# The last layer norm of a four-layer graph network: three blocks on GpSimd, and a root in two halves

## What was changed

In the last pair GpSimd normalises blocks 0 to 2 of slot 0 after slot 0's root, and VectorE only block 3, after slot 1's statistics. VectorE goes from slot 1's pre-activation to slot 1's residual. Its second half's residual now stands ahead of the first half's statistics. GpSimd makes slot 1's roots in two calls of two blocks each, and VectorE normalises slot 1 in two halves, each after its own root. The stores wait for counters to match.

```diff
         act_sel, dve_sel = once("first_q_stacked"), once("first_k_stacked")
         diag_made = once("diagonals_made")
         last_sum = once("last_first_graph_softplus_added")
-        last_rows = once("last_output_rows_made")
+        last_rows = [once(f"last_output_rows{s}_made") for s in SLOTS]
+        last_block = once("last_block_of_slot_0_made")
+        last_var, last_rstd = once("last_variances_made"), once("last_rstd_made")
         last_stored = once("last_output_rows_stored")
         squares_summed = once("bias_squares_summed")
         v1_whole = w_up[2][1][:, :, :].bitcast(F32)
...
 
                 for s in SLOTS:
                     for h in range(2):
-                        sp.wait_ge(last_rows, NB * s + 2 * h + 2)
+                        if (s, h) == (0, 1):
+                            sp.wait_ge(last_block, 1)
+                        sp.wait_ge(last_rows[s], 2 * h + 2 - (1 if (s, h) == (0, 1) else 0))
                         sp.dma_start(out_v[present[s]][:, 2 * h:2 * h + 2, :], XN[s][:, 2 * h:2 * h + 2, :]
                                      ).then_inc(last_stored, 16)
 
...
                     else:
                         total.then_inc(last_sum, 1)
 
-                def normalise_last(s, rows):
-
-                    dve.wait_ge(*pool_rstd.at(PAIRS, (4, s)))
+                def normalise_last(s, rows, made):
+
                     for b in rows:
                         dve.tensor_scalar(XN[s][:, b, :], PA[s][:, b, :], MV[s][:, b, 0:1], RSTD[s][:, b:b + 1],
-                                          ALU.subtract, ALU.mult).then_inc(last_rows, 1)
+                                          ALU.subtract, ALU.mult).then_inc(made, 1)
 
                 def keep_gram():
 
...
                         y_lo(it, 1, 3)
                         statistics(it, 4, 0)
                         pre_activation(it, 1)
-                        normalise_last(0, range(NB))
-                        for part in range(2):
-                            residual(it, 1, part)
-                            add_log(it, 1, part)
-                            statistics(it, 4, 1, range(2 * part, 2 * part + 2))
-                        normalise_last(1, range(NB))
+                        residual(it, 1, 0)
+                        add_log(it, 1, 0)
+                        residual(it, 1, 1)
+                        statistics(it, 4, 1, range(NB // 2))
+                        add_log(it, 1, 1)
+                        statistics(it, 4, 1, range(NB // 2, NB))
+                        dve.wait_ge(*pool_rstd.at(PAIRS, (4, 0)))
+                        normalise_last(0, range(NB - 1, NB), last_block)
+                        for h in range(2):
+                            dve.wait_ge(last_rstd, h + 1)
+                            normalise_last(1, range(2 * h, 2 * h + 2), last_rows[1])
 
             @block.gpsimd
             def _(pool):
...
                     for b in range(NB):
                         pool.tensor_scalar(XN[s][:, b, :], PA[s][:, b, :], MV[s][:, b, 0:1], RSTD[s][:, b:b + 1],
                                            ALU.subtract, ALU.mult).then_inc(*pool_out.step((s, b)))
+
+                def last_of_slot_0():
+
+                    pool.wait_ge(*pool_rstd.at(PAIRS, (4, 0)))
+                    for b in range(NB - 1):
+                        pool.tensor_scalar(XN[0][:, b, :], PA[0][:, b, :], MV[0][:, b, 0:1], RSTD[0][:, b:b + 1],
+                                           ALU.subtract, ALU.mult).then_inc(last_rows[0], 1)
+
+                def last_inverse(h):
+
+                    rows = slice(2 * h, 2 * h + 2)
+                    pool.wait_ge(*dve_aggr.at(PAIRS, (4, 1, 2 * h + 1)))
+                    pool.tensor_scalar(VE[1][:, rows], MV[1][:, rows, 1], LN_EPS, None, ALU.add).then_inc(last_var, 1)
+                    pool.wait_ge(last_var, h + 1)
+                    pool.tensor_tensor(RSTD[1][:, rows], VE[1][:, rows], neg_half[:, rows], ALU.pow).then_inc(last_rstd, 1)
 
                 pool.memset(ident[:, :], 0.0).then_inc(consts_made, 1)
                 pool.wait_ge(consts_made, 1)
...
                         bias(it, 0, 1)
                     else:
                         rstd(it, 4, 0)
-                        rstd(it, 4, 1)
+                        last_of_slot_0()
+                        for h in range(2):
+                            last_inverse(h)
 
 
 _SPLIT = ('x', 'adj', 'x_turned', 'adj_turned')
```

## What the kernel has to compute

```python
def _layernorm(x, axis=-1, eps=1e-5):
    m = jnp.mean(x, axis=axis, keepdims=True)
    v = jnp.var(x, axis=axis, keepdims=True)
    return (x - m) / jnp.sqrt(v + eps)
...
    neighbor = jnp.einsum('bij,bjf->bif', L, xn)
    pre = xn @ W_self + neighbor @ W_neigh
    return jax.nn.softplus(pre)
...
x = _layernorm(x + _L3_gnn_ref(x, adj, ...), axis=-1)
```

## Baseline

| | before |
|---|---|
| time, median of 3 | 472.74 us |
| the profiled execution, its own time | 474.95 us |
| its slowest core's span (the page) | 472.8 us |
| spans of the 8 cores | 465.2 to 472.8 us |
| busy: TensorE, VectorE, ScalarE, GpSimd | 93%, 73%, 63%, 26% |
| the last instruction of TensorE | 460.2 us |
| the last instruction of VectorE | 470.1 us |
| stores of the last pair | 4 x 256 KB |

### Profiler output for the unedited kernel

How to read it: one execution, slowest core, us unless ns; L and a number is a source line. 1 busy time by engine, 2 the same in 40 slices (tenths; PEclk the granted TensorE clock), 3 DMA queues, 4 the chain that set the end, 5 groups by cost and what they waited for, 6 DMA issues and landing times.

```text
span 472.8 us, 8406 instructions; the slowest of 8 cores (465.2 to 472.8 us)
## 1 busy us (share of the span) xinstructions
PE 441.7 (93%) x2978; PEld 363.8 (77%) x2978; DVE 347.3 (73%) x841; ACT 295.9 (63%) x621; POOL 123.7 (26%) x127
## 2 busy tenths in 40 slices
PE   7789999989999999999998899999999999999980
PEld 7577777767889877989887667777788976989770
DVE  5788889985668555587865998998565755577866
ACT  3458989884845228447564998997484336446552
POOL 1000400022744272020429360000368350010211
PEclk9798999999999999999998999999999999999995
DMA  7589768969900200005198697910700000000002
GB/s 174 173 206 305 211 170 224 228 147 304 334 2 1 68 0 1 0 2 202 19 244 212 150 207 227 259 67 2 231 16 1 0 1 0 1 1 1 1 0 89
DMA packets 29800, 52.98 MB, mean 112 GB/s; under 512 B 2032, under 2 KB 12400, under 8 KB 29680
## 3 DMA queue, kind: packets, MB, share of 16 engines
q1 hardware_dynamic: 29760, 52.45, 40.6%
HBM read 41.96 MB, written 14.68 MB: 120 GB/s over the span
## 4 chain that ended last, share of the span: by engine, by line
PE 80%; ACT 7%; DVE 6%; issue 4%; DMA 2%; SPq 0%; POOLq 0%; DVEq 0%; POOL 0%; ACTq 0%
PE bank L799 15%; PE bank L776 12%; PE bank L950 10%; PE bank L939 7%; PE bank L983 6%; PE bank L755 6%; PE bank L698 4%; PE bank L758 3%; PE bank L724 3%; PE bank L739 3%; PE bank L857 2%; PE bank L871 2%; PE bank L821 2%; DMA pT<-in_x_turned 2%; ACT probs L1210 2%
## 5 line engine op out<-in xcount | busy, mean ns | idle before, releaser
L1210 ACT ACTIVATE probs<-masked,nmax 128x512 f32<-128x512 f32 x128 | 91.9, 723 | 20.3 <-DVE nmax L1572 20.3
L1572 DVE CUSTOM_DVE_ANT_0 masked<-bank,mask 128x512 f32<-128x512 f32 x128 | 84.8, 680 | 11.9 <-PE bank L939 10.8
L950 PE MATMUL bank<-ident,probs 128*128 128x128 f32 x512 | 77.2, 275 | 2.8 <-ACT probs L1210 1.8
L950 PEld LDWEIGHTS bank<-ident,probs 128*128 128x128 f32 x512 | 62.4, 141 | 16.8 <-issue 5.3
L939 PE MATMUL bank<-stk 128*128 128x512 f32 x128 | 60.3, 477 | 4.8 <-DVE nmax L1572 2.4
L1454 DVE TENSOR_TENSOR hid_lo<-hid_z_cat,hid_hi 128x512 fp32r<-128x512 f32 x32 | 22.7, 710 | 32.0 <-ACT hid_z_cat L1115 31.7
L1202 ACT ACTIVATE pT<-bank 128x512 f32<-128x512 f32 x72 | 42.1, 590 | 2.8 <-PE bank L950 2.8
L1107 ACT ACTIVATE hid_hi<-hid_z_cat,vectors 128x512 fp32r<-128x512 f32 x32 | 23.1, 722 | 32.7 <-PE bank L799 32.0
L776 PE MATMUL bank<-stk,v_hi 128*128 128x512 f32 x128 | 41.4, 404 | 0.0
L1789 POOL COPY rexp<-rr 128x256 f32<-128x256 f32 x16 | 6.4, 401 | 127.3 <-DVE rr L1602 127.3
L1594 DVE COPY pT<-bank 128x512 f32<-128x512 f32 x56 | 38.3, 685 | 1.0 <-PE bank L950 1.0
(11 more groups left out here) (180 smaller groups left out, 1087.7 us busy)
## 6 DMA issues: line engine op xcount, KB each, us to landing
stk<-qk_parts SPq DMA_DIRECT2D x56, 256.0 KB, 6.4
qk_parts<-adjT_raw SPq DMA_DIRECT2D x8, 512.0 KB, 3.3
adjT_raw<-in_adj_turned SPq DMA_DIRECT2D x4, 1024.0 KB, 10.6
v_lo<-whole_V SPq DMA_DIRECT2D x4, 1024.0 KB, 10.5
qk_parts<-pT SPq DMA_DIRECT2D x6, 512.0 KB, 6.6
probs<-in_adj SPq DMA_DIRECT2D x2, 1024.0 KB, 13.7
pT<-in_adj SPq DMA_DIRECT2D x2, 1024.0 KB, 14.3
res<-in_x SPq DMA_DIRECT2D x4, 512.0 KB, 10.2
```

Source lines behind the costliest of these rows:

```text
L950: last = pe.transpose(bank[:, k * P:(k + 1) * P], PR[:, t % PROBS, k * P:(k + 1) * P], ident[:, :])
L1210: act.activation(PR[:, i % PROBS, :], SM[:, i % MASKED, :], ACT.Exp, scale=-1.0, bias=NMAX[:, i % MASKED:i % MASKED + 1], accum_out=RS[:, ...
L1572: dve.tensor_tensor_reduce(SM[:, i % MASKED, :], banks[4 + i % SCORE_BANKS][:, :], MASK[s][:, b, :], -float(HD) ** -0.5, 3.0e38, ALU.add, ...
```

## On the chip

About level: a run takes 0.44% less time than it did.

The kernel with the change took 470.89 us (median of 20 runs, 469.40 to 473.96), the kernel before 472.94 us in the same comparison (20 runs). The ratio is 0.9956, with a 95% interval of 0.9941 to 0.9972: 2.1 us faster, between 1.3 and 2.8 us (runs in which a whole die ran at a lower clock are left out of the ratio).

What follows compares the result with a forecast made beforehand. The bound was taken to be one VectorE and GpSimd chain after TensorE's last product. Three terms end VectorE 2.4 us earlier; less what the stores give back, 472.7 - 2.3 = 470.4 us, 8 in 10 between 469.5 and 471.7.

Steps and rivals of the forecast that it cites:

- Slot 0's 1.37 us leave VectorE's path: VectorE's tail: normalising four blocks of slot 0 no longer precedes slot 1's statistics, which should end near 465.8, not 467.23.
- A root of two columns takes 0.7 us: GpSimd's last root: two columns instead of four, estimated at 0.7 us against 1.04 us, 0.35 us less.
- Only two blocks stand behind the last root: VectorE's end: two blocks of slot 1 follow the last root, 0.69 us less; the other blocks fit in front.
- GpSimd's three blocks take 1.22 us each: GpSimd after slot 0's root at 460.47: three blocks end near 464.2, about when slot 1's first-half statistics are ready, costing nothing.
- the same blocks took 1222 to 1239 ns in the first pair: GpSimd's blocks in the first pair: their 1222 to 1239 ns each was the reason to expect no stretching.
- The way to be slower: GpSimd's blocks take twice 1.22 us beside VectorE, both half roots queue behind 467.9, kernel near 473.2 us; slower: chance 0.03.
- The closer stores: End of the kernel: three stores following each other at 0.7 us may give back 0.1 to 0.2 us.
- its own end of 467.6: VectorE's last instruction in the tail: should end near 467.6 instead of 470.08, 2.4 us earlier.

## Review

### Why the prediction was right, and where it was not

The main cause of the measured 2.1 us (ratio 0.9956, 0.9941 to 0.9972) is a shorter tail after TensorE's last product. From slot 1's last pre-activation to VectorE's last instruction the kernel before needs 8.92 us on every core. The changed one needs 6.68 us on five cores of its profile (the short form) and 7.46 us on three (the long form). With only slot 0's blocks moved to GpSimd, and VectorE's new order, the tail is 7.64 us (7.39 us on the one core with the long form); with only the root in two halves it is 8.03 us. The prediction forecast 2.3 us less, 470.4 us, and 470.89 us was measured.

The two forms differ in what a collision does. In the tail GpSimd's three blocks run beside VectorE's residuals (max(z, 0) + x) and its sums with the logarithm, which read both inputs from SBUF. In the long form VectorE keeps its usual durations and GpSimd is held up: its blocks take 5.12 us. In the short form GpSimd's blocks take 4.15 us, and VectorE loses 0.26 us.

- **Slot 0's 1.37 us leave VectorE's path, and slot 1's statistics end near 465.8, which is 4.64 us after the pre-activation.** Right in the main. They end 4.47 us after it in the long form and 4.72 us in the short one, against 6.07 us before. But 1.37 us is not the whole of it: slot 1's first residual begins 1.28 us earlier (0.08 us ahead of the pre-activation's end, before it was 1.20 us behind it). Another 0.32 us comes from the stretch between that residual's start and the last statistics, 4.55 us against 4.87 us, where of VectorE's work only the order is new. The prediction's sum has no term for the order, and no run put the order back alone.
- **A root of two columns takes 0.7 us.** Right: 0.72 to 0.73 us, against 1.04 us for four. The way to it was longer than added up: from the end of the last statistics to the start of the last two blocks it took 1.23 us, not 1.06 us, as the sum with epsilon took 0.28 us and not 0.23 us, and the steps between the instructions were longer too.
- **Only two blocks stand behind the last root.** Right: 0.73 us for the two. VectorE, done with the first half, stands 0.28 us until the last root is there; the prediction had the two meet.
- **GpSimd's three blocks take 1.22 us each and are done when slot 1's first half is ready, so they cost nothing.** This is the step that failed. They took 4.15 us on five cores and 5.12 us on three, not 3.66. In the long form GpSimd comes to the first half's root only 4.5 us after the pre-activation, when the last statistics are finished too, and both half roots queue up: VectorE idles 0.94 us and then 0.28 us. That costs 1.04 us of the tail. In the short form the cost is 0.26 us, and it falls on VectorE itself, whose statistics end at 4.72 us and not at 4.46 us. Both costs are measured against a kernel in which VectorE's residuals and sums read one input from PSUM and the waits and sizes are the same: there the blocks took 1.22 to 1.24 us on all eight cores and the tail 6.42 us.
- **The reason given for it, that the same blocks took 1222 to 1239 ns in the first pair.** That was read on one core, the slowest, where VectorE's instructions beside the blocks took at least one input from PSUM. On each of the seven other cores of the same profile one of the eight blocks took 1.88 to 2.00 us beside VectorE's making of the mask. So the profile of the kernel before held the warning.
- **The way to be slower: every block doubled to 2.44 us, and the kernel near 473.2 us.** The queue of both half roots is what the long form shows, but the blocks took 1.23, 2.27 and 1.64 us, so the tail was still 1.46 us shorter than before. That VectorE would be held up as well was not in it.
- **The closer stores take 0.1 to 0.2 us of the gain away.** No run shows this. The stores landed in 2.1 to 2.3 us on cores 0 and 7, before in 2.2 to 2.4 us on the slowest core, and from VectorE's end to the span's end the median is 2.8 us before and after.

There is luck in how close the number came. The terms of the sum put VectorE's end 6.4 us after the pre-activation, and without any collision it is 6.42 us, but only because the statistics that ended earlier than the sum has them and the root that came later cancel. From its own end of 467.6 the gain is 2.5 us, where the prediction says 2.4 us. And its range of 469.5 to 471.7 us is wide enough for both forms.

The mechanism, as the traces show it: an instruction of GpSimd that meets a VectorE instruction with both tensor inputs in SBUF at its start is held about until VectorE is through. On core 7 the second block began at 460.44, VectorE's sum and second residual ran back to back from 460.48 to 461.77, and the block took 1.03 us more than the first; the third began at 462.70 inside the next sum, which ran until 463.24, and took 0.41 us more. On core 0 it reads as if GpSimd came in between sum and residual: its second block took only 0.50 us more, and VectorE's residual 0.88 us instead of 0.68. Which of the forms a core has was other in a second profile of the same kernel (long on cores 0 and 1 there, on 3, 5 and 7 in the first).

The Trainium skill, GPSIMD Engine Reference, Specifications, says that GpSimd's SBUF interfaces are shared with VectorE and that it contends with VectorE's instructions that have two SBUF inputs; these traces agree (1.73 and 2.27 us beside two SBUF inputs, 1.22 us beside one SBUF and one PSUM input). The Trainium skill, SBUF — State Buffer, "SBUF: two separate sides", says that whoever starts first holds the port pair for its whole instruction and that the other is fully blocked. By the starts that the profile records this doesn't come out here. GpSimd's first block ran from 459.22 to 460.44 on core 7, VectorE's residual began inside it at 459.70 and took its usual 0.68 us. The second block began 0.04 us ahead of VectorE's sum and was held up all the same. The measurement decides: GpSimd doesn't hold VectorE up for its whole instruction.

The two parts of the change add up in the short form only. The move gives 1.3 us and the halves 0.9 us, together 2.2, and 2.2 us is what the change has there. In the long form the changed tail (7.46 us) is no shorter than with the move alone (7.39 us, one core): there the half roots are worth nothing, since GpSimd reaches the first of them no earlier than the last statistics.

What stays open is why one execution of a core falls in the long form and the next in the short one. The start of GpSimd's second block goes with it. Over 24 tails (two profiles of the changed kernel and one of the kernel with the move alone, eight cores each) the block began 40 to 47 ns ahead of VectorE's sum in all six of the long form, and 48 to 68 ns ahead in all eighteen of the short one, where the sum then took 0.73 to 0.75 us instead of 0.69. So a few nanoseconds of GpSimd's lead seem to decide, but no run varied that start, and this is not shown. Nor can the kernels with one half of the change be ranked by their times: their intervals, 0.9953 to 1.0017 and 0.9967 to 1.0032, are wider than their tails' gains. And the 20 timed executions of the changed kernel don't tell in which form their slowest cores were.

### What to carry to other kernels

When work moves from VectorE to GpSimd, look at what VectorE runs beside it. Here VectorE's instructions with two SBUF inputs stretched a 1.22 us block to as much as 2.27 us, and one long instruction with a single SBUF input stretched it to 1.88 us and more. Take GpSimd's duration from a stretch where VectorE has the same kinds of operands, and read it on every core of the profile: the slowest core alone showed no stretched block. With one input of VectorE in PSUM the collision was gone; what it would cost to have the right numbers there was not measured.

Before an engine gets both extra work and a smaller, earlier piece to serve (here the first half's root), check that the extra work ends before the early piece is ready, with its stretched duration. On the cores where it did not, the halving was worth nothing. And when the time of the slowest core scatters more than the change is worth, measure the changed stretch from a common event on each core: the tail repeated within 0.03 us for each form.

### What the runs showed of the hardware that was not expected

- A GpSimd `tensor_scalar` on 128 x 256 float32 took 1.22 to 1.24 us undisturbed, 1.64 us, 1.73 us or 2.27 us when it met VectorE instructions with two SBUF inputs, and VectorE's 0.68 us became 0.88 us in the short form.
- The same instruction took 1.88 to 2.00 us on seven cores of the kernel before, beside a VectorE `tensor_scalar` of 2048 columns with one SBUF input.
- The outcome has two discrete forms, 4.15 and 5.12 us for the three blocks, and a core can change from one to the other between executions: three long cores of eight in one profile, two in the next, one of eight with the single root.
- Two-column instructions of GpSimd suffer as well: 0.57 us instead of 0.29, and 1.20 instead of 0.73.
- A GpSimd block that had been running for 0.48 us did not hold up VectorE's residual at all (0.68 us).
